# A float32 mixture-of-experts kernel: gate product, split schedule and loop ends rearranged

**Profile.** The page is one execution under the profiler, slowest core; times in us unless marked ns, Lnnn a source line. Parts: engine busy times, 40 slices in busy tenths (PEclk is TensorE's granted clock), DMA queues, the critical chain, the costliest instruction groups (busy, mean ns, idle before and its releaser), DMA issues.

```text
span 277.1 us, 4975 instructions
## 1 busy us (share of the span) xinstructions
PE 263.9 (95%) x1342; PEld 214.7 (77%) x1342; DVE 132.4 (48%) x297; ACT 128.5 (46%) x244; POOL 111.6 (40%) x93
## 2 busy tenths in 40 slices
PE   6999999999988999999999999999999999999980
PEld 2659887888866787888888888888888888888860
DVE  2874847999748766563232332323233332323210
ACT  4376856544175874744343333434343433334330
POOL 0013120000814466464655456464644655442433
PEclk9999999999999999999999999999999999999997
DMA  6999899891969998556566575566475656665365
GB/s 220 405 412 482 306 435 386 308 344 49 329 234 340 407 337 195 112 94 115 108 106 126 82 148 89 105 118 125 97 117 112 107 120 95 108 112 70 38 78 76
DMA packets 17574, 52.98 MB, mean 191 GB/s; under 512 B 2384, under 2 KB 2400, under 8 KB 17200
## 3 DMA queue, kind: packets, MB, share of 16 engines
q0 software_dynamic: 8848, 21.06, 40.9%
q1 hardware_dynamic: 8704, 31.62, 30.2%
HBM read 38.26 MB, written 22.28 MB: 218 GB/s over the span
## 4 chain that ended last, share of the span: by engine, by line
PE 89%; DVE 4%; ACT 3%; DMA 1%; issue 1%; POOLq 1%; SPq 0%; ACTq 0%
PE bank L1013 18%; PE bank L880 16%; PE bank L1068 12%; PE bank L1070 12%; PE bank L1069 12%; PE bank L1052 5%; PE bank L1059 3%; DVE weights L588 3%; PE bank L867 2%; DMA wt_raw<-in_wT 1%; PE bank L868 1%; PE bank L908 1%; PE bank L932 1%; PE bank L995 1%; PE bank L915 1%; ACT weights L455 1%
## 5 line engine op out<-in xcount | busy, mean ns | idle before, releaser
L846 POOL DMA_INDIRECT out<-scaled,idx_s x39 | 61.9, 1587 | 80.7 <-ACT scaled L541 41.5
L1068 PE MATMUL bank<-weights,yt_hi 128*128 x156 | 64.6, 414 | 1.1 <-DVE yt_lo L588 1.1
L833 POOL DMA_INDIRECT yg<-y_rows,idx_g x39 | 43.5, 1114 | 50.8 <-issue 44.6
L1070 PE MATMUL bank<-weights,yt_hi 128*128 x156 | 61.1, 392 | 0.0
L1069 PE MATMUL bank<-weights,yt_lo 128*128 x156 | 60.8, 390 | 0.0
L1013 PE MATMUL bank<-weights,it_hi 128*128 x160 | 55.1, 387 | 0.8 <-ACT scaled L541 0.8
L588 DVE TENSOR_TENSOR yt_lo<-bank,yt_hi 128x512 fp32r<-128x512 f32 x39 | 27.0, 692 | 57.0 <-ACT yt_hi L560 57.0
L560 ACT CAST yt_hi<-bank 128x512 fp32r<-128x512 f32 x39 | 22.9, 588 | 49.5 <-PE bank L1052 49.4
L555 ACT ACTIVATE inter<-bank 128x256 f32<-128x256 f32 x39 | 15.0, 385 | 52.1 <-PE bank L1070 52.1
L784 DVE TENSOR_TENSOR inter<-inter,bank 128x256 f32<-128x256 f32 x39 | 16.4, 420 | 46.9 <-ACT inter L555 46.9
L1013 PEld LDWEIGHTS bank<-weights,it_hi 128*128 128x128 f32 x160 | 29.8, 188 | 7.0 <-issue 1.1
(11 more groups left out here) (152 smaller groups left out, 293.2 us busy)
## 6 DMA issues: line engine op xcount, KB each, us to landing
raw<-in_experts SPq DMA_DIRECT2D x24, 512.0 KB, 11.0
y_rows<-y_sb SPq DMA_DIRECT2D x16, 256.0 KB, 4.9
out<-in_x SPq DMA_DIRECT2D x8, 512.0 KB, 10.9
x_raw<-in_xT SPq DMA_DIRECT2D x7, 512.0 KB, 10.6
y_rows<-in_x SPq DMA_DIRECT2D x2, 1536.0 KB, 21.1
wt_raw<-in_wT SPq DMA_DIRECT2D x4, 256.0 KB, 4.6
w_nat<-in_w SPq DMA_DIRECT2D x1, 1024.0 KB, 7.7
yg<-y_rows,idx_g POOLq DMA_INDIRECT x39, 4.3
```

Source lines behind the costliest of these rows:

```text
L833: pool.indirect_dma_start(yg[:, s], None, y_rows, bass.IndirectOffsetOnAxis(idx_g[:, t:t + 1], 0)).then_inc(yg_in[s], 16)
L846: pool.indirect_dma_start(out, bass.IndirectOffsetOnAxis(idx_s[:, t:t + 1], 0), scaled[:, s], None, compute_op=ALU.add).then_inc(added[s], 16)
L1068: mm(ps_h[par][:], yt_hi[:, par, k], hi(e_up, k), start=(k == 0), stop=False)
L1070: final = mm(ps_h[par][:], yt_hi[:, par, k], lo(e_up, k), start=False, stop=(k == KD - 1))
```

**Starting point.**

| | before |
|---|---|
| median of 3 runs | 279.19 us (278.59 to 280.02) |
| the profiled execution | 278.96 us, span 277.1 us |
| TensorE matmul (PE) busy | 263.9 us (95%) |
| VectorE (DVE) busy | 132.4 us (48%) |
| ScalarE (ACT) busy | 128.5 us (46%) |
| GpSimd (POOL) busy | 111.6 us (40%) |
| chain that ended last | PE 89%, DVE 4%, ACT 3%, DMA 1% |
| granted TensorE clock, mean of the span | 0.995 |

**Reference program.**

```python
def _L0_cond_ref(x, W, A, Bm, scalings, adapter_idx):
    H = jnp.einsum('btd,od->bto', x, W)
    xa = jnp.einsum('btd,brd->btr', x, A[adapter_idx])
    delta = jnp.einsum('btr,bor->bto', xa, Bm[adapter_idx])
    return H + delta * scalings[adapter_idx][:, None, None]

def _L0_ffn_ref(x, w_gate, wi_0, wi_1, wo):      # 8 experts, 2 a token
    logits = jnp.dot(xf, w_gate)
    top_logits, top_idx = jax.lax.top_k(logits, K)
    weights = jax.nn.softmax(top_logits, axis=-1)
    ...
    inter = jax.nn.silu(h0) * h1                 # h0, h1: 128 tokens x 256
    out_sorted = jax.lax.ragged_dot(inter, wo, group_sizes)
    ...
    return out.reshape(b, s, d)

return x + _L0_ffn_ref(_L0_cond_ref(x, W, A, Bm, scalings, idx), w_gate, wi_0, wi_1, wo)
```

**Modification.** It has five parts.

1. The product of W and of the adapters with the gate is made transposed at once: 16 small products for W and 4 for the adapters, each with the gate's eight columns moving, instead of a product in rows, two copies by ScalarE and five transposes. The split of batch 2 of x moves behind the gate's.
2. Twelve pairs instead of nine are split before the loop; ScalarE does the last three after its copy of y block 13. The rest come one a step (two in step 5, the low part of one of them a step later).
3. Two of expert 4's three loads are issued ahead of the stores of y blocks 14 and 15, when 12 blocks are done.
4. VectorE, not ScalarE, copies the last y block; tile 0 is transposed into two banks and split by halves, and its up product starts on the first half; in step 1 the turn moves into the up product.
5. At the end the second last down product is cut in another place, the last one takes its low parts last and waits for them there; GpSimd reads the counts for the last three scatters ahead.

```diff
--- before.py
+++ after.py
@@ -33,8 +33,10 @@
 EARLY_TILES = YG_SLOTS = GROUP = 4
 
 
-EARLY_PAIRS = 3 * PAIRS
-LATE_PAIRS = {-1: (9,), 0: (10, 11), 1: (12, 13), 2: (14, 15), 3: (16, 17), 4: (18, 19), 5: (20,), 6: (21,), 7: (22,), 8: (23,)}
+EARLY_PAIRS = 4 * PAIRS
+LATE_PAIRS = {-1: (12,), 0: (13,), 1: (14,), 2: (15,), 3: (16,), 4: (17,), 5: (18, 19), 6: (20,), 7: (21,), 8: (22,), 9: (23,)}
+
+LOW_LATER = (19,)
 
 
 FIRST_TILE = [TILES - min(TILES, (min(EXPERTS - e, TOP) * TOKENS + (P - 1) * (EXPERTS - e)) // P) for e in range(EXPERTS)]
@@ -142,7 +144,6 @@
     wt_raw = put("wt_raw", [P, KD, D], F32, top[0])
     wt_lo = put("wt_lo", [P, KD, D], F32R)
     y_sb = put("y_sb", [P, Y_SLOTS, D], F32)
-    g8 = put("g8", [EXPERTS, D + ADAPTERS * RANK], F32, top[0] - 2 * D * 4)
     assert top[0] <= end_weights
     top[0] = end_weights
 
@@ -239,7 +240,6 @@
     ps_y = bank[0:Y_RING]
     ps_xa = [bank[3][0:ROWS, 0:SEQ], bank[4][0:ROWS, 0:SEQ]]
     ps_log = [bank[5 + i][:, 0:2 * EXPERTS].rearrange("p (j e) -> p j e", j=2) for i in range(2)]
-    ps_g8 = [bank[7][0:EXPERTS], bank[6][0:EXPERTS, 256:256 + ADAPTERS * RANK]]
     ps_wg = bank[5][:, 64:64 + KD * EXPERTS]
     ps_g = bank[6][:, 64:64 + EXPERTS]
     ps_gate = bank[6][0:2 * RANK, 128:128 + BATCHES * EXPERTS]
@@ -267,7 +267,6 @@
     wait_carried = S("wait_carried")
 
     setup_done, dve_chain, scal_done = S("setup_done"), S("dve_chain"), S("scal_done")
-    g8_done, g8_copied = S("g8_done"), S("g8_copied")
     gate_product, gate_copied = S("gate_product"), S("gate_copied")
     w_gate_done, w_gate_hi, w_gate_lo = S("w_gate_done"), S("w_gate_hi"), S("w_gate_lo")
     wt_hi_done, wt_lo_done = S("wt_hi_done"), S("wt_lo_done")
@@ -275,13 +274,14 @@
     a_hi_done, a_lo_done, a_ready = S("a_hi_done"), S("a_lo_done"), S("a_ready")
     b_hi_done, b_lo_done = S("b_hi_done"), S("b_lo_done")
     xa_done, xl_done, xa_hi_done, xa_lo_done = S("xa_done"), S("xl_done"), S("xa_hi_done"), S("xa_lo_done")
-    y_done, y_copied = S("y_done"), S("y_copied")
+    y_done, y_copied, last_y_copied = S("y_done"), S("y_copied"), S("last_y_copied")
     logits_done, gap_done, gap_exp_done, chosen_done = S("logits_done"), S("gap_done"), S("gap_exp_done"), S("chosen_done")
     choice_done = S("choice_done")
     rank_done, onehots_done, list_done, tables_done = S("rank_done"), S("onehots_done"), S("list_done"), S("tables_done")
     ones_done, w_hi_done, w_lo_done = S("ones_done"), S("w_hi_done"), S("w_lo_done")
 
     t_yt, t_yt_hi, t_yt_lo = S("t_yt"), S("t_yt_hi"), S("t_yt_lo")
+    half_yt_hi, half_yt_lo = S("half_yt_hi"), S("half_yt_lo")
     t_up, t_silu, t_inter = S("t_up"), S("t_silu"), S("t_inter")
     t_it, t_it_hi, t_it_lo = S("t_it"), S("t_it_hi"), S("t_it_lo")
     t_down, t_scaled = S("t_down"), S("t_scaled")
@@ -349,7 +349,10 @@
                     load_pair(e, i)
 
             def store_y(tb):
-                sp.wait_ge(y_copied, tb + 1)
+                if tb == BLOCKS - 1:
+                    sp.wait_ge(last_y_copied, 1)
+                else:
+                    sp.wait_ge(y_copied, tb + 1)
                 sp.dma_start(y_rows[tb * P:(tb + 1) * P, :], y_sb[:, tb % Y_SLOTS]).then_inc(y_stored[tb % Y_SLOTS], 16)
 
             def start_out(part):
@@ -415,12 +418,16 @@
             store_y(12)
             store_y(13)
             group_stored(2)
+
+            sp.wait_ge(y_done, 12)
+            sp.wait_ge(xa_done, BATCHES)
+            load_pair(4, 0)
+            load_pair(4, 1)
             store_y(14)
             store_y(15)
             group_stored(3)
-            load_expert(4)
+            load_pair(4, 2)
             sp.wait_ge(y_done, BLOCKS)
-            sp.wait_ge(xa_done, BATCHES)
             for e in range(5, EXPERTS):
                 load_expert(e)
             for i in range(2):
@@ -475,15 +482,11 @@
             nc.scalar.copy(a_cat[:, :, :, 0, :], a_raw[:]).then_inc(a_hi_done, 1)
             act.wait_ge(b_in, 16)
             nc.scalar.copy(b_hl[:, 0], b_raw[:]).then_inc(b_hi_done, 1)
-            act.wait_ge(g8_done, 1)
-            nc.scalar.copy(g8[:, 0:D], ps_g8[0]).then_inc(g8_copied, 1)
-            act.wait_ge(g8_done, 2)
-            nc.scalar.copy(g8[:, D:], ps_g8[1]).then_inc(g8_copied, 1)
-            split_x(2)
             act.wait_ge(w_gate_done, 1)
             for s in range(2):
                 final = nc.scalar.copy(a_hl[:, s, :, AROWS:AROWS + EXPERTS], ps_wg.rearrange("p (k e) -> p k e", k=KD))
             final.then_inc(w_gate_hi, 1)
+            split_x(2)
             split_x(3)
             split_x(4)
             act.wait_ge(scal_done, 1)
@@ -517,13 +520,16 @@
             nc.scalar.activation(gap_exp[:], gap[:], ACT.Exp).then_inc(gap_exp_done, 1)
             split_pair(1)
             split_pair(2)
-            for tb in range(6, BLOCKS):
+            for tb in range(6, BLOCKS - 1):
                 copy_y(tb)
                 if tb == 6:
 
                     nc.scalar.activation(silu_in[:], sconst[:, 0:1], ACT.Silu)
-                if tb - 3 < EARLY_PAIRS:
+                if tb - 3 < 3 * PAIRS:
                     split_pair(tb - 3)
+                if tb == 13:
+                    for u in range(3 * PAIRS, EARLY_PAIRS):
+                        split_pair(u)
 
             def scale_out(t, par):
                 if ok(t - 2):
@@ -557,7 +563,14 @@
                     act.wait_ge(t_yt, t + 2)
                     if not (known(t) and t < 1):
                         act.wait_ge(t_up, t)
-                    nc.scalar.copy(yt_hi[:, (par + 1) % 2], ps_yt[(par + 1) % 2][:].rearrange("p (k n) -> p k n", k=KD)).then_inc(t_yt_hi, 1)
+                    k = slice(0, KD)
+                    whole = ps_yt[(par + 1) % 2][:].rearrange("p (k n) -> p k n", k=KD)
+                    if known(t) and t == -1:
+
+                        nc.scalar.copy(yt_hi[:, 0, 0:KD // 2], whole[:, 0:KD // 2]).then_inc(half_yt_hi, 1)
+                        k = slice(KD // 2, KD)
+                        whole = ps_h[1][:].rearrange("p (k n) -> p k n", k=KD)
+                    nc.scalar.copy(yt_hi[:, (par + 1) % 2, k], whole[:, k]).then_inc(t_yt_hi, 1)
                 if known(t) and t >= TILES:
                     high_inter(t, par)
                     scale_out(t, par)
@@ -778,20 +791,35 @@
             for u in range(PAIRS, EARLY_PAIRS):
                 split_pair(u)
 
+            dve.wait_ge(y_done, BLOCKS)
+            dve.wait_ge(y_stored[(BLOCKS - 1) % Y_SLOTS], 16 * ((BLOCKS - 1) // Y_SLOTS))
+            V.tensor_copy(y_sb[:, (BLOCKS - 1) % Y_SLOTS], ps_y[(BLOCKS - 1) % Y_RING][:]).then_inc(last_y_copied, 1)
+
             def step(t, par):
                 if ok(t - 1):
                     dve.wait_ge(t_silu, t)
                     V.tensor_tensor(inter[:], inter[:], ps_h[(par + 1) % 2][:, M:2 * M], ALU.mult).then_inc(t_inter, 1)
+                for u in late_pairs(t - 1):
+                    if u in LOW_LATER:
+                        split_pair(u)
                 if ok(t + 1):
+                    s = (par + 1) % 2
+                    k = slice(0, KD)
+                    whole = ps_yt[s][:].rearrange("p (k n) -> p k n", k=KD)
+                    if known(t) and t == -1:
+                        dve.wait_ge(half_yt_hi, 1)
+                        low(yt_lo[:, 0, 0:KD // 2], whole[:, 0:KD // 2], yt_hi[:, 0, 0:KD // 2]).then_inc(half_yt_lo, 1)
+                        k = slice(KD // 2, KD)
+                        whole = ps_h[1][:].rearrange("p (k n) -> p k n", k=KD)
                     dve.wait_ge(t_yt_hi, t + 2)
-                    s = (par + 1) % 2
-                    low(yt_lo[:, s], ps_yt[s][:].rearrange("p (k n) -> p k n", k=KD), yt_hi[:, s]).then_inc(t_yt_lo, 1)
+                    low(yt_lo[:, s, k], whole[:, k], yt_hi[:, s, k]).then_inc(t_yt_lo, 1)
                 if ok(t - 1):
                     dve.wait_ge(t_it_hi, t)
                     s = (par + 1) % 2
                     low(it_lo[:, s], ps_it[:, 0:M].rearrange("p (k n) -> p k n", k=KM), it_hi[:, s]).then_inc(t_it_lo, 1)
                 for u in late_pairs(t):
-                    split_pair(u)
+                    if u not in LOW_LATER:
+                        split_pair(u)
 
             steps(dve, step)
 
@@ -832,27 +860,33 @@
                 carry_wait()
                 pool.indirect_dma_start(yg[:, s], None, y_rows, bass.IndirectOffsetOnAxis(idx_g[:, t:t + 1], 0)).then_inc(yg_in[s], 16)
 
-            def scatter(t):
+            def others(t):
+
+                return pool.value_load(wait_i[0:1, t:t + 1], min_val=16, max_val=16 * TILES)
+
+            def scatter(t, before):
                 s = t % 2
-                if t >= 1:
-                    before = pool.value_load(wait_i[0:1, t:t + 1], min_val=16, max_val=16 * TILES)
-                pool.wait_ge(t_scaled, t + 1)
                 if t == 0:
                     pool.wait_ge(out_is_x, 16 * BLOCKS // 2)
                 pool.wait_ge(added[s], 16 + 16 * (t // 2))
```

(89 more changed lines are left out.)

**Outcome.** Slower: a run takes 0.52% more time than it did.

| | before | changed |
|---|---|---|
| median of 20 runs each | 278.91 us (278.50 to 280.41) | 280.58 us (278.55 to 284.22) |
| ratio to before | | 1.0052, 95% interval 1.0028 to 1.0075 |
| the profiled execution | 278.96 us, span 277.1 us | 281.60 us, span 279.8 us |
| mean granted TensorE clock, profiled execution | 0.995 | 0.976 |

What follows compares the result with a forecast made beforehand. TensorE, busy for 95% of the span, was taken to set the time before and inside the loop; gains of 0.8 + 0.9 + 1.7 + 0.3 = 3.7 us, some possibly returning as new waits, gave 275.7 us, range 274.3 to 277.8.

Steps and rivals of the forecast that it cites:

- Gate product: Ahead of the loop: 40 passes with few moving columns take about 4.0 us instead of 4.8; gain 0.8 us.
- That TensorE's time counts in full ahead of the loop: Before and inside the tile loop TensorE, busy 95%, sets the time; its changes count in full unless another wait replaces them.
- Start of the loop: First up product's 1.1 us wait for yt_lo: last y copy on VectorE and split halves recover some 0.9 us.
- Three waits for inter: In the loop, 2.1 us together: fewer splits a step remove the two later and half the first; gain 1.7 us.
- the rest, put down to the sequencer: Part of the 1.7 us forecast for the inter waits: the sequencer's own delay at each, no separate size given.
- The strongest way to the other side: Before the loop: expert 3's late loads hold up ScalarE's y copy of block 14; loop some 3 us late, about 279.8 us.
- End: The 0.8 us before the last down product halves; ScalarE and the last two scatters take part back; gain 0.3 us.

**Why the prediction was wrong.**

The main cause of the measured outcome is TensorE's granted clock, the share of its full speed that it was given. While the new gate product ran, 40 passes with eight moving columns each, it fell from 1.00 to 0.50 at about 14 us of the span, and it stayed there up to 24 us in the profiled execution. The stage before the loop ended 3.8 us later than before, more than everything else in the change gained. Three runs show it: with the gate product alone in the old kernel the time rose by 2.6 us by the medians (ratio 1.0109, 1.0070 to 1.0149), at a clock of 0.54 from 14 to 18 us and 0.60 from 18 to 22; with the gate product put back in the changed kernel the clock stayed at 1.00 and the time was 277.82 us, not 280.58; with ten useless matmuls of 512 columns put between the small ones the clock stayed at 1.00 too, and the products of x with the adapters, which come next, began 3.55 us earlier, in spite of some 2.4 us of added work.

- **Gate product, forecast 0.8 us faster: the step that failed.** The forecast took the price of a small pass (0.10 us) from eight of them among large matmuls, and 40 of them in a row were thought to cost the same. The first 20 did. Then the clock fell, the other passes took 0.18 to 0.21 us (11 in 2 us; the last eight 1.71), and the twelve base matmuls behind them, which the change does not touch, 5.32 us instead of 3.16. So gate product and base matmuls took 11.8 us where the forecast had 7.2. The Trainium skill ("TensorE: Matmul & The Clock Gate", Part 1) has a clock gate set the clock by how busy TensorE has been lately; here the engine is busy by the record all the time and the clock fell all the same, so that the record of busy time could not have warned. At full clock there would be a saving, by an estimate: with the filling matmuls between them four passes took 0.34 us, so 40 take 3.4 us, and the old product with its transposes took 4.8. No run kept the clock up without added work.
- **That TensorE's time counts in full ahead of the loop: right, and it turned against the forecast.** The lag of 3.76 us behind the gate product stood unchanged at the end of the stage. At the start of the loop and at the end of the kernel it did not count in full: there the chain that ended last ran through DMA transfers after the change, as told below.
- **Start of the loop, forecast 0.9 us faster for the first up product: near.** Its wait for the low part of the first transposed tile fell from 1.1 to 0.4 us.
- **Three waits for inter, the product that VectorE makes for the turn, forecast 1.7 us faster: partly wrong.** About 1.5 us of the 1.7 were the two later waits and half of the first; the rest, put down to the sequencer, no row shows. The two later waits went and the first shrank from 1.1 to 0.5 us. The forecast's reason, that one split a step leaves VectorE more room, fits this, but no run tries it alone. But expert 4's third load is issued behind the last y stores, its split comes a step sooner than before, and ScalarE stood 1.84 us idle for it, with the second tile's silu behind; TensorE waited 1.0 us, and 1.3 us were lost between the first two down products. The two loads that were moved ahead of the y stores have a part in this: with them ahead the last two stores landed 4.3 us after their issue instead of 2.6, and the third load is issued only then. The chain that ended last, which before passed here by the engines alone, now runs through that landing (4.61 us) and this load (3.27 us). From the end of the first stage to the third last down product the loop gained 1.5 us where 2.6 had been forecast. With the old gate product and the third load issued as early as the other two the waits for inter went altogether, and 1.4 us of waiting for a gather came, as the y stores then landed 2.0 us later still and the gather reads what they store; by the medians 0.7 us were won against the old gate product alone (277.15 and 277.82 us).
- **The strongest way to the other side was named in the wrong place.** It was put at expert 3's loads, which were to hold up a y copy ahead of the loop and bring the time to 279.8 us. That the measured 280.58 us lie near this is chance. ScalarE waited 0.21 us for the last of them, and it was done with their splits 1.52 us ahead of its copy of y block 14.
- **End, forecast 0.3 us faster: wrong, 0.4 us slower in the profiled execution.** The forecast was that the wait before the last down product would shrink by half. It fell from 0.8 to 0.7 us only. The changed kernel waits there for the high part of the turned tile alone, which was ready at 270.14 us (269.77 + 0.37), and the product still began at 270.91. So something else ends this wait; the row of the weight load names TensorE's own issue, 1.14 us after the change and 1.10 before. What holds the issue was not tried. Nor did this wait set the end any more: the chain that ended last leaves TensorE after the third last down product and goes through the last three scatters, of which the second waits for the first to land. In each of the four kernels measured with the new end the second starts 4.80 to 4.82 us after the first, in the two with the old end 4.60. Why it takes longer no run shows.

With the old gate product, and so with the clock kept, what the change does in the loop and at the end is worth 0.8 us (ratio 0.9973, 0.9960 to 0.9985), against the 2.9 us that the forecast had for these parts.

**What to carry to other kernels.**

A product turned round so that few columns move may be cheaper at full clock (by the estimate above 3.4 us against 4.8), but here a row of 40 such passes cost TensorE half its clock, and the work behind them paid: look at the granted clock by short slices after each such change, and not at busy time. Where such a row is needed, try larger matmuls between its passes, useful ones if there are any: ten of 512 columns kept the clock at 1.00 here. A load issued early is early only if the split that waits for it has all its parts, and what is queued behind it lands later: here 1.7 us for two loads ahead of two stores, and 2.0 more for a third.

**What was not expected of the hardware.**

The granted clock fell without an idle moment: TensorE was busy in 2.00 of every 2.00 us from 10 to 26 us, and the clock went from 0.98 (12 to 14 us) to 0.50 (14 to 16 us) while passes of eight columns ran. It came back only at about 24 us in the changed kernel, after twelve matmuls of 512 columns at 0.43 us each, and between 20 and 22 us in the old kernel with the same gate product. The mean clock of the span was 0.973 to 0.987 in all 20 runs of the changed kernel, and 0.991 to 0.997 in those of the kernel before that were taken beside the experiments, so that by these means the fall belongs to every run. The times of the changed kernel also spread more, over 4.1 us without its three longest against 1.9 for the kernel before. That the clock does this is not shown, as the kernel with the filling matmuls spread over 3.1 us in nine of its ten executions, at a mean clock of 0.989 to 0.995.
